# Two swaps of issue order in an attention and mixture-of-experts kernel: row maximum before the low part of queries and keys on VectorE, attended values before the high part of the turned probabilities on ScalarE

**Profiler page.** One profiled execution on the slowest core, in us unless ns is written; L12 is line 12 of the kernel. 1 busy time (PEld: TensorE's weight loads), 2 busy tenths in 40 slices (PEclk: granted clock), 3 DMA queues, 4 the chain that ended last, 5 costly groups with the idle time before them and its releaser, 6 DMA issues.

```text
span 1560.2 us, 38495 instructions
## 1 busy us (share of the span) xinstructions
PE 1504.2 (96%) x11680; PEld 1440.2 (92%) x11680; DVE 1283.8 (82%) x3129; ACT 1071.8 (69%) x2929; POOL 939.8 (60%) x1237
## 2 busy tenths in 40 slices
PE   6999999999999999999999999999999999999878
PEld 5889999999899999999899999989999999999767
DVE  7888888888888888878888888898888888877556
ACT  5766677777667766777677676767776767767545
POOL 4666666666555655587666455576676556655624
PEclk9999999999999999999999999999999999999989
DMA  6643433333577777455688777658788777877813
GB/s 189 196 150 95 120 96 96 96 95 102 167 225 229 220 219 217 118 129 149 176 242 239 208 225 223 180 154 241 233 245 237 238 218 238 264 225 222 299 52 115
DMA packets 181595, 287.78 MB, mean 184 GB/s; under 512 B 23696, under 2 KB 116880, under 8 KB 181136
## 3 DMA queue, kind: packets, MB, share of 16 engines
q1 hardware_dynamic: 170640, 255.94, 57.0%
q0 software_dynamic: 10752, 29.37, 5.9%
HBM read 156.51 MB, written 61.60 MB: 140 GB/s over the span
## 4 chain that ended last, share of the span: by engine, by line
PE 73%; DVE 12%; issue 6%; ACT 3%; SPq 2%; POOL 2%; DMA 1%; DVEq 0%; ACTq 0%; POOLq 0%
PE gen_ps L592 20%; PE qk_ps L592 16%; PE o_ps L592 10%; PE proj_ps L592 9%; PE s_ps L592 9%; PE pT_ps L633 6%; PE gen_ps L711 2%; DVE sums L1070 2%; PE gen_ps L678 1%; DVE neg_max L1063 1%; DVE pT_s_lo L1005 1%; PE gen_ps L686 1%; DMA k_s<-qk_s 1%; POOL stage L1438 1%; DVE xn L1050 1%
## 5 line engine op out<-in xcount | busy, mean ns | idle before, releaser
L1402 POOL CAST o_s_hi<-stage 128x256 fp32r<-128x256 f32 x256 | 102.5, 401 | 413.9 <-ACT stage L822 413.1
L848 ACT ACTIVATE stage<-s_ps,neg_max 128x128 f32<-128x128 f32 x1024 | 293.1, 373 | 74.7 <-DVE neg_max L1063 73.3
L1393 POOL TENSOR_TENSOR stage<-stage,inv_sums 128x512 f32<-128x512 f32 x256 | 266.7, 1042 | 11.7 <-DVE inv_sums L1072 11.7
L822 ACT CAST pT_s_hi<-pT_ps 128x512 fp32r<-128x512 f32 x256 | 150.8, 589 | 130.2 <-PE pT_ps L633 129.3
L592 PE MATMUL s_ps<-k_s,qk_s 128*128 128x256 f32 x1536 | 226.0, 283 | 3.6 <-DMA k_s<-qk_s 2.3
L1070 DVE TENSOR_REDUCE sums<-stage 128x4 f32<-128x512 f32 x256 | 172.8, 675 | 44.5 <-ACT stage L848 43.0
L592 PEld LDWEIGHTS s_ps<-k_s,qk_s 128*128 128x128 f32 x1536 | 201.1, 189 | 4.5 <-DMA k_s<-qk_s 2.8
L1005 DVE TENSOR_TENSOR qk_s<-qk_ps,qk_s 128x512 fp32r<-128x512 f32 x256 | 176.2, 688 | 31.0 <-ACT qk_s L822 26.1
L1404 POOL TENSOR_TENSOR o_s_lo<-stage,o_s_hi 128x256 fp32r<-128x256 f32 x256 | 188.8, 738 | 20.8
L1005 DVE TENSOR_TENSOR pT_s_lo<-pT_ps,pT_s_hi 128x512 fp32r<-128x512 f32 x256 | 171.8, 671 | 30.8 <-ACT pT_s_hi L822 28.7
L822 ACT CAST v_s_hi<-gen_ps 128x512 fp32r<-128x512 f32 x129 | 75.8, 587 | 176.5 <-PE gen_ps L592 176.5
(11 more groups left out here) (367 smaller groups left out, 4696.5 us busy)
## 6 DMA issues: line engine op xcount, KB each, us to landing
w_block<-expert_table SPq DMA_DIRECT2D x147, 512.0 KB
k_s<-qk_s SPq DMA_DIRECT2D x512, 128.0 KB
stage<-sorted_x SPq DMA_DIRECT2D x147, 128.0 KB, 2.5
sorted_y<-stage SPq DMA_DIRECT2D x147, 128.0 KB
x_raw<-in_x SPq DMA_DIRECT2D x32, 256.0 KB
c_raw<-in_ctxT SPq DMA_DIRECT2D x32, 256.0 KB, 3.3
stage<-in_x SPq DMA_DIRECT2D x32, 256.0 KB, 3.6
x_kept<-x SPq DMA_DIRECT2D x32, 256.0 KB, 3.8
```

Source lines behind the costliest of these rows:

```text
L822: last = act.copy(to, of)
L848: last = act.activation(probs[p % 2][:, k, :], s_ps[:, k * P:(k + 1) * P], ACT.Exp, bias=neg_max[p % 2][:, k:k + 1])
L1393: pool.tensor_tensor(probs[b][:, :, :], probs[b][:, :, :], inv_sums[b][:, :].unsqueeze(2).broadcast_to([P, 4, P]), ALU.mult).then_inc(prob ...
L1402: pool.tensor_copy(hi[:, :, :], o_full).then_inc(o_hi, 1)
```

**Starting point.**

| | us |
|---|---|
| median of 3 runs (lowest, highest) | 1564.38 (1560.76, 1565.78) |
| the profiled execution: time | 1562.21 |
| the profiled execution: span | 1560.2 |

**Reference program.**

```python
x = x + xattn(layernorm(x), ctx_768)      # 64 x 128 tokens of 256; 16 heads of 64; keys and values of ctx (192 wide)
x = x + ffn(layernorm(x))                 # 8 experts, top 2, SiLU, then combine_w
# xattn, for each batch row of the 64:
q = (x @ Wq);  k, v = y @ Wkv             # per head: 128 x 64
atten = softmax(q k^T * DK**-0.5)
out = (atten @ v) @ Wproj + bproj
```

**Patch.** In each slot ScalarE copies the attended values of slot u-2 out of PSUM before, and no longer after, it makes the high part of the turned probabilities of slot u-1. In each slot VectorE makes the row maximum of the scores of slot u+1 before, and no longer after, the low part of the queries and keys of slot u+3. No instruction is added, removed or changed.

```diff
@@ ScalarE, each slot
                 if now:
                     exps(i, u)
+                if u < 2 and before:
+                    attended(i - 1, 6 + u)
+                if u >= 2 and now:
+                    attended(i, u - 2)
                 if u == 0 and before:
                     pT(i - 1, 7)
                 if u > 0 and now:
                     pT(i, u - 1)
-                if u < 2 and before:
-                    attended(i - 1, 6 + u)
-                if u >= 2 and now:
-                    attended(i, u - 2)
                 if s - 2 in plan.turn:
                     tanh(plan.turn[s - 2][2])
@@ VectorE, each slot
                 if s - 3 in plan.mix:
                     combined(plan.mix[s - 3])
+                if u < 7 and now:
+                    row_max(i, u + 1)
+                if u == 7 and nxt:
+                    row_max(i + 1, 0)
                 if u < 5 and now:
                     qk(i, u + AHEAD)
                 if u >= 5 and nxt:
                     qk(i + 1, u - 5)
-                if u < 7 and now:
-                    row_max(i, u + 1)
-                if u == 7 and nxt:
-                    row_max(i + 1, 0)
                 general(s, "early")
```

**Effect.** Change in run time: -0.3%.

Over 12 runs of each, the changed kernel took 1557.52 us (median; 1554.02 to 1564.66), the kernel before 1562.83 us (1560.5 to 1565.78). The ratio is 0.997, 95% interval 0.9956 to 0.9985: 4.7 us less (0.003 of 1562.83), between 2.3 and 6.9. (The two medians themselves lie 5.3 us apart.)

The account below looks back on a forecast made before the run. The prediction took TensorE to bound attention, so that swaps could change only its waits. Gains of 4 and 1 us less a 3 us loss made 2 us less: 1562.5 us, range 1556 to 1571.

Parts of the forecast that it names:

- the sum: Whole kernel: gains of 4 and 1 us less a loss of 3 us, so 2 us less time.
- A time within 0.3%: Whole kernel: the outcome of no difference beyond 0.3%, chance 0.53, against 0.25 faster and 0.22 slower.
- TensorE sets the pace, so only its waits can be won.: Attention: TensorE is busy 199.60 of 200 us in one stretch; swaps on VectorE or ScalarE only win back or add waits.
- The copy fills ScalarE's gap and GpSimd finishes the probabilities earlier: 4 us.: 184 of 256 slots: copy fills ScalarE's 0.70 us waits; TensorE's 6.4 us wait for GpSimd's probabilities shrinks by 4 us.
- The earlier row maximum is worth 1 us, as hardly anything of TensorE's hangs on it alone.: Exponentials start sooner where ScalarE waited 73.3 us in 108 places; TensorE hardly waits for that alone, so 1 us gained.
- The later high part costs 3 us.: Other 72 slots: high part 0.73 us later; ten low-part waits grow 0.4 us, 4 us cut to 3 for earlier exponentials.
- the bad case: 64 slots with little general TensorE work: late VectorE stalls each 0.2 us more, no gain elsewhere, time 1577 us.
- The low part of queries and keys is wanted only in the next slot.: VectorE in each slot: this low part comes one row maximum later, but is needed only in the next slot.

**Why the prediction had the direction right, and the size and the place of the gain wrong.**

The forecast was 1562.5 us, 2 us less than before, inside 1556 to 1571. The kernel took 1557.52 us against 1562.83, ratio 0.997 (0.9956 to 0.9985), so 4.7 us less (2.3 to 6.9): in the range and on the side of the sum, but over twice its size. A time within 0.3% had been called likeliest; the measured 0.3% stands at that border.

**Main cause.** The gain comes from copying the attended values first on ScalarE, at the edge of each pair of batch rows, and VectorE's earlier row maximum removes what that copy would cost there. In the first slot of a pair TensorE has, in many pairs, no other job between the scores and the attended product, and so follows closest on the other engines: before, its projection began 0.05 us after GpSimd's low part, and the turned probabilities of the next slot 0.05 us after GpSimd's normalising. With the copy first, GpSimd finished those 1.10 and 0.81 us ahead of TensorE, and between 60 and 740 us TensorE gained 1.5 us at the projections and 2.2 us at the turned probabilities. It did so only in pairs in whose first slot it had neither an expert block nor a general job, 9 of the 17 that begin between 60 and 740 us (about 0.17 and 0.24 us in each); in a pair with an expert block there GpSimd had been 0.19 and 0.60 us ahead before the change, and nothing was won. ScalarE's swap alone gave 0.9981 (0.9971 to 0.999); VectorE's alone gave nothing, 1.0008 (0.9998 to 1.0019). ScalarE's swap in the first slot only, with VectorE's in the last slot only, gave 0.9955 (0.994 to 0.9971): these two places in sixteen gave no less than all of them.

**TensorE sets the pace, so only its waits can be won.** Right. ScalarE's wait for the row maximum fell from 73.3 to 28.3 us with VectorE's swap alone, and the time did not fall.

**The copy fills ScalarE's gap and GpSimd finishes the probabilities earlier: 4 us.** Right in size and in its second half: GpSimd was earlier, and TensorE's weight loads waited 2.4 us for the probabilities in place of 6.4. Its first half did not hold: the gain at the pairs' edge did not arise where ScalarE had a gap to fill. In the first slots that won between 60 and 740 us, ScalarE made the high part straight behind the exponentials before the change and did not wait for TensorE at all; the copy pushed the high part back and still paid. In the five pairs where ScalarE did wait there (0.42 to 0.62 us each, between 425 and 610 us) TensorE gained nothing at either step. The same chain also fed the projection, which the sum left out: 1.5 us between 60 and 740 us, and 1.3 us more in the last pair's slots (0.38 + 0.47 + 0.47, the steps into the projection's first matmuls).

**The earlier row maximum is worth 1 us, as hardly anything of TensorE's hangs on it alone.** This step failed. It is worth nothing alone, but with the copy first it decides. In the first slot exponentials, copy and high part now stand in a row on ScalarE, and the exponentials wait for the row maximum of the slot before. Where that row maximum was late (ScalarE's swap alone, or both swaps with this one row maximum left behind) TensorE lost 3.5 to 3.9 us at that slot's attended product between 60 and 740 us; where it was early, it lost 0.2 us or gained 0.4. The two swaps were summed as if they were independent.

**The later high part costs 3 us.** TensorE's waits for the low part of the turned probabilities did grow, by 1.7 us (22.8 to 24.5), but where it was traced not because the high part was late. The forecast had it arrive late in slots with little general work, and named 64 such slots for the bad case. In the first slot VectorE's swap took that away. In the last slot TensorE did lose 1.5 us between 60 and 740 us (0.09 to 0.16 us in 11 of the 17 pairs), yet the high part was ready long before VectorE took it up (261.25 + 0.59 us against 262.65 in one pair). VectorE itself came later, by a stretched instruction, as the section on the hardware has it.

**The low part of queries and keys is wanted only in the next slot.** Nearly right: TensorE's steps into queries and keys grew by 0.5 us in all between 60 and 740 us with VectorE's swap alone.

**The other parts of the balance.** In the slots away from the edge the whole change lost 1.5, 1.0 and 0.8 us (slots 7, 5 and 2) between 60 and 740 us, and what cost it the last two was not isolated; from 1030 us to 1440 it won 1.4 us at a transpose in slot 4, which also showed with ScalarE's swap alone. In the profiled execution the changed kernel then waited 3 us more at the switch to the dense stage, for an expert block's rows:

```profile
PEld gen_ps L711 <- issue: 3.4, 1, 3.4
```

The wait was 2.5 us with VectorE's swap in all slots but the last and 0.9 us with ScalarE's swap alone. The DMA engines are full there (337 to 348 GB/s in both kernels' traces), but what lengthens this wait was not isolated, and it stays open whether it belongs to the change.

**The clock.** Part of the difference between the two profiled spans goes with the clock. In attention each had one short stretch at 1.2 GHz, before near 745 us (mean granted clock 0.83 from 740 to 750), after near 1025 us (0.83 from 1020 to 1030). TensorE's lead (how much earlier a matmul starts in the changed kernel than before) grew by 2.0 us across the first and shrank by 1.2 us across the second, which leaves 0.8 us of this pair of traces to the clock and whatever else stands there. The larger part stands in the dense stage, before and after (the third number from the end is the mean granted clock):

```profile
1470.00:1515.00 45.00, 34.02 (x159) 29.04 (x158) 20.79 (x43) 18.83 (x41) 11.28 (x15) 0.81 0.28 93
```
```profile
1470.00:1515.00 45.00, 33.74 (x181) 28.89 (x182) 24.43 (x55) 20.23 (x44) 13.73 (x18) 0.89 0.20 61
```

Here TensorE's lead grew by 2.4 us (3.0 to 5.4), on instructions that the change does not touch. Over all runs the mean granted clock was 0.9913 in the kernel before (29 runs) and 0.9917 in the changed one. Within one kernel a run with 0.001 more of it was about 0.9 us shorter; by that estimate the clock accounts for under 0.5 us of the measured gain of the whole change, for 1.2 us of the 2.2 us of ScalarE's swap in the first slot alone (0.9926 against 0.9913), and for 1.4 us of the 7.0 us of the two places together (0.9925 against 0.9909 in the kernel before beside it). So the gain of ScalarE's swap in the first slot alone is not clear of noise once the clock is taken off; that of the whole change and that of the two places together are. Whether the order itself moves the clock stays open.

**What to carry to other kernels.**

Find the slot where the bounding engine follows closest on another engine's finished work (here 0.05 us, in one slot of eight, and there only in the pairs where it has no other job in the slot) and reorder there: two places gave 0.9955, all sixteen gave 0.997, though the intervals overlap (0.994 to 0.9971, 0.9956 to 0.9985). Do not add up reorderings on different engines: a swap that is worth nothing alone can pay for the cost of another, and only runs of each alone, and of both at one place, tell. Before a difference of a few us is put down to the order, set the granted clocks of the two traces side by side. Leave slots that have slack as they are, since a shift there can still collide with something.

**What the runs showed of the hardware that was not expected.**

A tiny VectorE instruction in the routing (`hot`, 128x16) took almost twice its time once the order change put GpSimd's copy beside it. Before and after (count, ns min/median/max):

```profile
L1140 DVE TENSOR_TENSOR hot<-stage x28: 174/175/330, 104.8 to 1304.2; 128x16 fp32r<-128x16 f32 x28
```
```profile
L1140 DVE TENSOR_TENSOR hot<-stage x28: 176/326/329, 104.9 to 1299.4; 128x16 fp32r<-128x16 f32 x28
```

In one pair, GpSimd and VectorE after:

```profile
261.29 0.40 POOL L1402 CAST o_s_hi<-stage 128x256 fp32r<-128x256 f32 x1 [1.89 <-ACT stage L822]
...
261.39 0.33 DVE L1140 TENSOR_TENSOR hot<-stage 128x16 fp32r<-128x16 f32 x1
```

The instruction ended at 261.72, just behind the copy's 261.69. With ScalarE's swap in all slots 27 of the 28 took over 0.3 us; with it in the first slot only, 1 of 28, as before. In the changed kernel GpSimd's copy stood beside it in 23 of these 27, had begun about 0.1 us before it, and ended about 0.03 us before it ended. The 0.15 us are about what the attended product of the last slot lost (0.13 to 0.16 us in ten of the 17 pairs between 60 and 740 us). The Trainium skill, "SBUF — State Buffer", section "SBUF: two separate sides", says that VectorE and GpSimd share a pair of ports as an exclusive lock, held for the whole instruction, which a VectorE operation with two SBUF inputs takes against a GpSimd one that reads SBUF. By that rule, the trace agrees in the 23 places beside the copy: both inputs of `hot` are in SBUF, GpSimd's copy reads SBUF, and the later one ends just after the first. In the other four an indirect DMA of GpSimd stood beside it, and in two of them `hot` ended 0.18 us before that did, so these two do not show it. An order change on ScalarE that sends GpSimd's work earlier thus costs VectorE time, although no instruction of VectorE was moved.
